# A three-layer graph kernel: store order in the mean layer, the loads and clears of the front part, and the padding tiles of the last chunk

## The edit

In "sage" the stores of `node_h` and `node_z` of chunk n are issued in that chunk's own turn, behind the load of the next `node_in`, and not one turn later. In the front part the edge loads of 97 rows become loads of 96 rows and of one, and the clear of `acc` goes from GpSimd to ScalarE and VectorE in four parts. In all three stages the last chunk's five tiles of padding alone are not gathered, and the counts that wait for rows follow. In the attention stages VectorE waits for `rescaled` ahead of `attend`.

```diff
+REAL = -(-(EDGES - (NCH - 1) * CE) // P)
+MISSING = [(CT - REAL) * (k == (NCH - 1) % SLOTS) for k in range(SLOTS)]
...
+        EVEN = whole // 16 * 16
+        CUT = ACC_TILES // 4 * AW
...
             def _(pool):
-                pool.wait_ge(s_ev, EDGE_STEPS + 2)
-                pool.wait_ge(s_eT, 2 * CT + 1)
-                pool.wait_ge(s_estore, 48)
-                pool.wait_ge(s_pen, 16 * HEADS)
-                pool.memset(accf, 0.0).then_inc(s_xz, 1)
...
-                    sp.dma_start(d_i[0:whole, 1:CE + 1], dst[0:whole * CE].rearrange("(c e) -> c e", e=CE)).then_inc(s_eload, 16)
+                    sp.dma_start(d_i[0:EVEN, 1:CE + 1], dst[0:EVEN * CE].rearrange("(c e) -> c e", e=CE)).then_inc(s_eload, 16)
+                    sp.dma_start(d_i[EVEN:whole, 1:CE + 1], dst[EVEN * CE:whole * CE]
+                                 .rearrange("(c e) -> c e", e=CE)).then_inc(s_eload, 16)
...
             def _(act):
+                def cleared(part):
+                    nc.scalar.activation(accf[:, part * CUT:(part + 1) * CUT], zero_c[:, 0:1].broadcast_to([P, CUT]),
+                                         ACT.Copy).then_inc(s_xz, 1)
                 for i in range(HALVES):
+                    if i in (10, 12):
+                        if i == 10:
+                            act.wait_ge(s_eT, 2 * CT + 1)
+                            act.wait_ge(s_ev, EDGE_STEPS + 2)
+                            act.wait_ge(s_estore, 48)
+                            act.wait_ge(s_pen, 16 * HEADS)
+                        cleared((i - 10) // 2)
...
             def _(dve):
                 for i in range(8, HALVES):
+                    if i == 10:
+                        ...
+                        V.memset(accf[:, 2 * CUT:3 * CUT], 0.0).then_inc(s_xz, 1)
+                    if i == 12:
+                        V.memset(accf[:, 3 * CUT:], 0.0).then_inc(s_xz, 1)
                     half_stats(i)
...
+            def rows_in(g, c, left):
+                return 16 * CT * (g.use + c // SLOTS) + 16 * (CT if left else REAL)
...
-            def attend(dve, n, tiles):
+            def attend(dve, n, tiles, tail=False):
                 V = nc.vector
+                if not tail:
+                    dve.wait_ge(s["rescaled"], n + 1)
+                    dve.sem_inc(dve_turn, 1)
...
-                        def node_moves(n, first=False, last=False):
-                            if first:
-                                tiles = slot_tiles(sp, 0, 2 * PAIRS)
-                            else:
-                                tiles = slot_tiles(sp, PAIRS * n - PAIRS, (2 if last else 3) * PAIRS)
-                                h_z_store(sp, n - 1, tiles[0:PAIRS])
-                                tiles = tiles[PAIRS:]
+                        def node_moves(n, last=False):
+                            tiles = slot_tiles(sp, PAIRS * n, (1 if last else 2) * PAIRS)
                             x1_store(sp, n, tiles[0:PAIRS])
                             sp.wait_ge(s["node_xout"], 16 * PAIRS * n + 16 * PAIRS)
                             if not last:
                                 x1_load(sp, tiles[PAIRS:])
+                            h_z_store(sp, n, tiles[0:PAIRS])
...
-                        def gather(g, c, peeled):
+                        def gather(g, c, peeled, real=CT):
...
-                                for t in range(q * QT, q * QT + QT):
+                                for t in range(q * QT, min(q * QT + QT, real)):
                                     pool.indirect_dma_start(
...
                         for c in range(TAIL):
-                            gather(at(pool, ITER), c, False)
+                            gather(at(pool, ITER), c, False, REAL if c + 1 == TAIL else CT)
```

More of the change, by code:

```diff
@@ L65 @@
 DONE = NT - PAIRS
-assert TAIL >= 2 and TAIL % SLOTS == NCH % SLOTS and UNROLL * QUADS % SB == 0 and UNROLL * QUADS % BANKS == 0 and NCH == NT and NT == NG * GROUP and NCH == EDGES // CE + 1 <= P and EDGES % QE and PAD_NODE >= NODES
+REAL = -(-(EDGES - (NCH - 1) * CE) // P)
+MISSING = [(CT - REAL) * (k == (NCH - 1) % SLOTS) for k in range(SLOTS)]
+assert 0 < REAL <= CT and TAIL >= 2 and TAIL % SLOTS == NCH % SLOTS and UNROLL * QUADS % SB == 0 and UNROLL * QUADS % BANKS == 0 and NCH == NT and NT == NG * GROUP and NCH == EDGES // CE + 1 <= P and EDGES % QE and PAD_NODE >= NODES
 @dataclass
@@ L392, in edge_loads @@
                         sp.dma_start(d_most, dst[EDGES - 1:EDGES].unsqueeze(0).broadcast_to([NCH, 1])).then_inc(s_eload, 16)
-                    sp.dma_start(d_i[0:whole, 1:CE + 1], dst[0:whole * CE].rearrange("(c e) -> c e", e=CE)).then_inc(s_eload, 16)
+                    sp.dma_start(d_i[0:EVEN, 1:CE + 1], dst[0:EVEN * CE].rearrange("(c e) -> c e", e=CE)).then_inc(s_eload, 16)
+                    sp.dma_start(d_i[EVEN:whole, 1:CE + 1], dst[EVEN * CE:whole * CE]
+                                 .rearrange("(c e) -> c e", e=CE)).then_inc(s_eload, 16)
                     sp.dma_start(d_i[whole:whole + 1, 0:rest + 1],
                                  dst[whole * CE - 1:EDGES].unsqueeze(0)).then_inc(s_eload, 16)
-                    sp.dma_start(s_i[0:whole, :], src[0:whole * CE].rearrange("(c e) -> c e", e=CE)).then_inc(s_eload, 16)
+                    sp.dma_start(s_i[0:EVEN, :], src[0:EVEN * CE].rearrange("(c e) -> c e", e=CE)).then_inc(s_eload, 16)
+                    sp.dma_start(s_i[EVEN:whole, :], src[EVEN * CE:whole * CE]
+                                 .rearrange("(c e) -> c e", e=CE)).then_inc(s_eload, 16)
                     sp.dma_start(s_i[whole:whole + 1, 0:rest], src[whole * CE:EDGES].unsqueeze(0)).then_inc(s_eload, 16)
@@ L451, in _ @@
                         between[i]()
-                sp.wait_ge(s_xz, 1)
+                sp.wait_ge(s_xz, 4)
                 for tab in (x1_tab, hin_tab):
@@ L544, in _ @@
                                       sq.rearrange("p (h t) -> p h t", h=HEADS)[:, :, 0])
-                dve.wait_ge(s_eload, 112)
+                dve.wait_ge(s_eload, 144)
                 step = [0]
@@ L667, in _ @@
                 for i in range(8, HALVES):
+                    if i == 10:
+                        dve.wait_ge(s_eT, 2 * CT + 1)
+                        dve.wait_ge(s_ev, EDGE_STEPS + 2)
+                        dve.wait_ge(s_estore, 48)
+                        dve.wait_ge(s_pen, 16 * HEADS)
+                        V.memset(accf[:, 2 * CUT:3 * CUT], 0.0).then_inc(s_xz, 1)
+                    if i == 12:
+                        V.memset(accf[:, 3 * CUT:], 0.0).then_inc(s_xz, 1)
                     half_stats(i)
@@ L1078, in _ @@
                             if not gat and c >= SLOTS:
-                                node_moves(c - SLOTS, first=(c == SLOTS))
+                                node_moves(c - SLOTS)
                             if gat and c >= 2:
@@ L1107, in _ @@
                                 node_moves(n, last=(n + 1 == NCH))
-                            h_z_store(sp, NCH - 1, slot_tiles(sp, PAIRS * (NCH - 1), PAIRS))
                             node_stored(sp, NCH)
@@ L1286, in _, with quad @@
                         z = at(pe, 0)
-                        def quad(g, c, q, nth, between=None):
+                        def quad(g, c, q, nth, between=None, left=2):
                             n = g.n + c
@@ L1297, in quad @@
                             else:
-                                pe.wait_ge(s["rows"][k], 16 * CT * (g.use + c // SLOTS) + 16 * CT)
+                                pe.wait_ge(s["rows"][k], rows_in(g, c, left))
                             if nth is None or nth * QUADS + q >= BANKS:
@@ L1398, in chunk @@
                             ahead = gat and left >= 2
-                            quad(g, c, 0, nth)
+                            quad(g, c, 0, nth, left=left)
                             if not gat:
@@ L1407, in chunk @@
                                 h1_transposes(pe, g.n + (c - 1))
-                            quad(g, c, 1, nth)
+                            quad(g, c, 1, nth, left=left)
                             if not gat and nth != 0:
@@ L1418, in chunk @@
                                 tile_ends(n + 1)
-                            quad(g, c, 2, nth, (lambda: carry_rows(n + 1)) if more else None)
+                            quad(g, c, 2, nth, (lambda: carry_rows(n + 1)) if more else None, left)
                             if not gat:
@@ L1425, in chunk @@
                                 er_products(g2, c2, 0, nth2)
-                            quad(g, c, 3, nth, (lambda: w_cols(n + 1, None if nth == 0 else MOVED * n)) if more else None)
+                            quad(g, c, 3, nth, (lambda: w_cols(n + 1, None if nth == 0 else MOVED * n)) if more else None, left)
                             if not gat:
@@ L1519, in scans, with pack_el @@
                                                  ALU.add, ALU.max).then_inc(s[done_b], 1)
-                        def pack_el(g, c):
```

(11 more changed lines are left out.)

## The program it belongs to

```python
h = relu(layernorm(x))
# layer 0: mean over incoming edges
mean = segment_sum(h[src], dst) / max(deg, 1)[:, None]
x = x + h @ W_self.T + b_self + mean @ W_neigh.T
h = relu(layernorm(x))
# layers 1 and 2: attention with 4 heads of 64, twice
z = (h @ W).reshape(n, 4, 64)
el, er = sum(z * al, -1), sum(z * ar, -1)
e = leaky_relu(el[src] + er[dst], 0.2)
alpha = segment_softmax(e, dst)
h = elu(segment_sum(z[src] * alpha, dst) + h + b)
# end
out = x + h
```

## Baseline

| what | value |
|---|---|
| time, median of 3 (lowest, highest) | 6689.53 us (6681.51, 6690.01) |
| profiled execution: its own time, its span | 6686.42 us, 6684.5 us |
| busy: PE, DVE, ACT, POOL | 74%, 64%, 58%, 69% |
| 0 to 230 us (front): POOL busy, granted clock | 23.95 us, 1.00 |
| 230 to 2498 us (about "sage") | 1505.17 us, 0.80 |
| 2498 to 4590 us (about "gat0") | 1505.02 us, 0.97 |
| 4590 to 6684 us (about "gat1") | 1545.41 us, 0.91 |

### Its profile

The page is one execution under the profiler, slowest core; times in us unless marked ns, Lnnn a source line. Parts: engine busy times, 40 slices in busy tenths (PEclk is TensorE's granted clock), DMA queues, the critical chain, the costliest instruction groups (busy, mean ns, idle before and its releaser), DMA issues. The chain is left out here.

```text
span 6684.5 us, 118960 instructions
## 1 busy us (share of the span) xinstructions
PE 4921.5 (74%) x24993; PEld 3856.0 (58%) x24993; DVE 4272.9 (64%) x12481; ACT 3860.7 (58%) x10736; POOL 4579.6 (69%) x4731
## 2 busy tenths in 40 slices
PE   1366666666666666888888888886888888888886
PEld 0255555555555555666666666664666666666664
DVE  4333343333333345888788878874888888888887
ACT  1444444444444435777777777764666666666664
POOL 1477666666666646777777777773777777777774
PEclk9977887778777787999999999997999999999998
DMA  4555555555555544555555555553555555555554
GB/s 144 158 170 162 157 155 158 154 151 153 154 158 156 153 123 115 151 149 149 151 150 149 149 151 150 149 148 87 147 145 144 145 147 147 147 145 146 146 145 113
DMA packets 657343, 980.53 MB, mean 147 GB/s; under 512 B 174523, under 2 KB 505914, under 8 KB 656444
## 3 DMA queue, kind: packets, MB, share of 16 engines
q0 software_dynamic: 225792, 629.71, 35.0%
q1 hardware_dynamic: 431238, 347.99, 16.5%
HBM read 788.14 MB, written 189.07 MB: 146 GB/s over the span
## 5 line engine op out<-in xcount | busy, mean ns | idle before, releaser
L1131 POOL DMA_INDIRECT slots<-z_tab,rec x3136 | 3048.8, 972 | 965.2 <-issue 932.1
L1304 PE MATMUL pair<-slots,onehot 128*128 128x260 f32 (+1 forms) x9408 | 2633.2, 422 | 156.8 <-DMA slots<-h_tab,rec 121.9
L1304 PEld LDWEIGHTS pair<-slots,onehot 128*128 128x128 f32 x9408 | 1842.6, 206 | 515.6 <-issue 247.5
L1164 ACT ACTIVATE onehot<-lanes,rec 128x128 f32<-128x128 f32 x4704 | 1495.1, 389 | 1046.6 <-PE pair L1304 1034.6
L1131 POOL DMA_INDIRECT slots<-h_tab,rec x1568 | 1505.2, 960 | 702.2 <-issue 443.1
L1488 DVE SCALAR_TENSOR_TENSOR acc<-pair,rec,acc 128x260 f32 (+1 forms) x2352 | 1030.6, 478 | 953.8 <-PE pair L1304 888.7
L1595 DVE TENSOR_TENSOR slots<-slots,ps_w 128x1040 f32<-128x1040 f32 x784 | 941.5, 1222 | 84.7 <-PE ps_w L1381 72.2
L1352 PE MATMUL ps_x<-w_self_neigh,er_x 128*64 128x128 f32 x6272 | 840.7, 284 | 87.8 <-ACT w_self_neigh L1176 87.4
L1167 ACT ACTIVATE onehot<-onehot,one_c 128x512 f32<-128x512 f32 x1176 | 848.7, 722 | 38.2
L1352 PEld LDWEIGHTS ps_x<-w_self_neigh,er_x 128*64 128x64 f32 x6272 | 695.2, 141 | 207.3 <-ACT w_self_neigh L1176 165.9
L827 PE MATMUL pair<-ident,er_x 128*128 128x128 f32 x396 | 109.7, 432 | 757.3 <-ACT er_x L786 757.3
(11 more groups left out here) (222 smaller groups left out, 5649.4 us busy)
## 6 DMA issues: line engine op xcount, KB each, us to landing
z_tab<-node_z SPq DMA_DIRECT2D x396, 132.0 KB
node_in<-hin_tab SPq DMA_DIRECT2D x398, 128.0 KB
slots<-z_tab,rec POOLq DMA_INDIRECT x3136
node_lhs<-x_tab SPq DMA_DIRECT2D x200, 128.0 KB
out<-wz SPq DMA_DIRECT2D x199, 128.0 KB
node_in<-x_tab SPq DMA_DIRECT2D x198, 128.0 KB
x_tab<-node_in SPq DMA_DIRECT2D x198, 128.0 KB, 2.3
hin_tab<-er_x SPq DMA_DIRECT2D x198, 128.0 KB
```

The source lines that it names most:

```text
L1131: pool.indirect_dma_start(slots[:, k, t, 0:width], None, table, bass.IndirectOffsetOnAxis(ap=rec[:, c, t:t + 1], axis=0),).then_inc(s["row ...
L1164: nc.scalar.activation(onehot[:, b, t, :], lanes[:, :], ACT.Abs, bias=rec_f[:, c, col:col + 1]).then_inc(s["wz0"], 1)
L1304: last = T.matmul(banks[(QUADS * c + q) % BANKS][:, 0:cols_in], onehot[:, b, t, :], slots[:, k, q * QT + t, 0:cols_in], start=(t == 0), st ...
```

## Timing with the edit

Faster: a run takes 5.5% less time than it did.

The changed kernel takes 6320.65 us (median of 4 runs, 6320.39 to 6324.62), against 6687.83 us for the kernel before on the same chip: a ratio of 0.9454, with an interval of 0.9437 to 0.947. In the profiled executions the span fell from 6684.5 to 6322.7 us, 361.8 us.

The account below looks back on a forecast made before the run. The prediction took the mean stage as held by ScalarE's store wait, then paced by GpSimd's gathers. Its sum was 6689.5 - 265 (mean stage) - 67 (front) - 3 (attention) = 6354 us, 8 in 10 between 6315 and 6430.

Parts of the forecast that it names:

- ScalarE waited about 6 us a chunk: Mean stage: ScalarE waits about 6 us per chunk for the previous chunk's node_h store; without it the chain needs about 17 us.
- GpSimd's gathers would then set the pace: Mean stage: with the wait gone, gathers at 1.24 us each bound a chunk at 19.9 us.
- 265 us: Mean stage: total gain forecast, from 240 us of GpSimd's wait, about 20 us of drain and 6 us of gathers.
- 240 us of GpSimd's wait: Mean stage: 240 us of GpSimd's 255.5 us wait for TensorE was to be gained.
- 20 us of a shorter drain: End of the mean stage: about 20 us gained, with TensorE estimated to lag by one chunk.
- 6 us of five gathers: Mean stage: leaving out five gathers was to save 6 us.
- 61.65 us wait for edge loads of 97 rows: Front part: VectorE's 61.65 us idle for slow 97-row loads was to fall to about 9 us with 96 rows and one.
- a cast, put at 0.5 us: Front part: VectorE's 0.5 us cast takes 21.46 us during GpSimd's clear of acc; moving the clear was to end that.
- the 7 us that the moved clears were to cost: Front part: the clears on ScalarE and VectorE were to cost some 7 us back.
- the front was to give 67 us: Front part: net gain of 67 us from faster edge loads and the moved clear, after the clears' cost.
- The prediction gave them 3 us: Attention stages: gathers run ahead of other engines, so leaving five out gives 3 us in all; the added wait follows finished work.
- The opposite case: Mean stage: SyncE issues loads late, adding a store's 4 us to each of 98 chunks, about 7015 us; chance of slower 0.02.

## Afterwards

### Why the prediction was right, and where its terms were off

**Main cause: one wait in the mean stage.** The prediction said that ScalarE waited about 6 us a chunk for the late store of the previous chunk's normalised rows (`node_h`), that the new order would take this wait away, and that GpSimd's gathers would then set the pace. All three held. ScalarE's wait for that store, 604.0 us over the stage, is gone. Its group before and after (count, busy us and mean ns, idle us and what ended it):

```profile
L786 ACT ACTIVATE er_x<-node_in,node_nbias,node_rstd 128x256 f32<-128x256 f32 x198 | 108.0, 592 | 605.4 <-DMA hin_tab<-er_x 604.0
...
L813 ACT ACTIVATE er_x<-node_in,node_nbias,node_rstd 128x256 f32<-128x256 f32 x198 | 108.0, 592 | 49.9 <-DVE node_nbias L903 49.9
```

GpSimd's wait for TensorE fell from 255.5 to 3.7 us; a chunk takes 20.4 us and not 22.8 us. The cause is this wait: with the old store order put back alone the kernel took 6593.12 us, 272.5 us more than the changed one. With the old order for the store of `node_z`, as many bytes stored and nothing waiting for a store of `node_h`, it took 6324.71 us. So what cost the time was that ScalarE waited for that store to land, and not SyncE's late turn as such.

**Its size.** The prediction gave 265 us, from 240 us of GpSimd's wait, 20 us of a shorter drain and 6 us of five gathers. The stage gave 265.1 us, but in other parts: 232.1 us up to the last gather, the five gathers among them, and 33.0 us behind it. That the total agrees so closely is luck: two errors cancel, and with the old order the stage took 2270.8 to 2285.7 us in three traces. The drain, what is left behind the last gather, was set too low. As the prediction took it, TensorE is now about one chunk behind when the last gather ends (34.05 us up to the memset behind the loop); but before it had 11 of its quads, nearly three chunks, still to begin (67.05 us). Part of GpSimd's wait was also not to be had: the profile's "issue" time between gathers rose from 443.1 to 472.3 us, since every gather that had followed a wait still needs its 0.30 us.

**Where it stops.** Only about 2.4 us of the 6 us a chunk became time. The rest turned into a new wait of TensorE: between 300 and 2000 us it waits 433 us for gathered rows, where in the kernel before it waited 581 us for the rows that ScalarE writes behind the store. The gain ends where the next engine is full: 16 gathers at 1.26 us are 20.2 us.

**The front part.** The prediction read two things from VectorE's rows: the 61.65 us wait for edge loads of 97 rows, to fall to about 9 us (it is 7.00 us), and a cast, put at 0.5 us (it is 0.36 us), that took 21.46 us beside GpSimd's clear of `acc`. Both were right and independent. With the loads split alone the first gather came 54.1 us earlier, with the clear moved alone 21.6 us, and with both 75.4 us. The step that failed here is the 7 us that the moved clears were to cost. The two waits shrank by 75.75 us together and the first gather moved by 75.4 us, so the clears cost next to nothing: they lie ahead of waits for loads of `x` (the front was to give 67 us).

The Trainium skill's page "SBUF — State Buffer", section "A bandwidth-pool intuition that's wrong (but worth ruling out)", states that GpSimd and a two-port VectorE instruction do not run at the same time, one fully blocks. The traces agree in that an instruction of VectorE was held to the end of the clear: the cast for 21.46 us in the kernel before, and one or both of the two instructions behind it, 22.33 us together, in the kernel with the loads split alone. That these are two-port instructions no run here shows. For the loads, the Trainium skill's page "DMA: Bandwidth & Descriptors", section "Why a DMA increments its semaphore by 16 and not by 1", states that a DMA runs on the largest number of engines, up to 16, that divides the slowest dimension of both sides. 97 is prime, and the trace agrees: 27 GB/s in most slices between 15 and 75 us of the kernel before, with the 16 engines under a tenth busy, where the changed one, with 96 rows and one, has 245 GB/s on average between 12 and 23 us.

**The attention stages.** The prediction gave them 3 us, on the reading that the gathers run ahead of the other engines there and that five fewer change nothing. This step failed: the second of them became 20.6 us shorter. An engine that idles for hardly anything but issue is not ahead of the others, it sets their pace. In that stage of the kernel before GpSimd waited 6.1 us for TensorE and 6.4 us for a record, and its 1568 gathers fill 2022.6 of 2060.1 us. VectorE's waits in the kernel before, between 4590 and 6640 us, say the same (tile and line that waited, for what, us in total, times, longest us); the prediction did not use this row:

```profile
DVE soft L1526 <- DMA slots<-z_tab,rec: 99.2, 53, 3.6
```

VectorE waited 53 times for gathered rows in the 98 chunks. So fewer gathers shorten the stage; five at 1.29 us (2022.6 us over 1568) are 6.4 us, an estimate. With all 16 tiles gathered again the kernel took 6335.23 us, 10 to 15 us more than the changed one over three stages (14.6 us by time, 9.9 us by span), of which 1.7 to 4.9 us lie in this stage, by which of the three traces with 11 tiles and the changed attention stages it is compared with.

The rest of the 20.6 us comes with shorter gathers: their mean in that stage fell from 985 to 976 ns, about 15 us over 1563 of them. This goes with the new wait in front of `attend`, and not with the number of tiles. The four traces without the wait, one of them with 11 tiles, have a mean of 981 to 985 ns in this stage and 958 to 960 ns in the first attention stage; the four with it, one of them with 16 tiles, have 976 to 977 ns and 965 to 967 ns. Taken out of the changed kernel alone, it brings the means back to 981 and 960 ns. So the wait shortens the gathers of one stage and lengthens those of the other, and as a whole it costs nothing: without it 6320.36 us. In the first attention stage the longer gathers took back what the five fewer gave; it became only 1.5 us shorter. Why the wait changes what a gather takes is open.

**The sum.** 6354 us was forecast and 6320.65 us measured, 33 us lower: about 19 us in the attention stages, 8 us in the front part, and most of the rest because the medians differ by more (367.2 us) than the profiled spans (361.8 us), from which these terms are read. The opposite case, SyncE parked on the tail of `node_z` and late with the next loads, did not come: GpSimd's waits for a record in the mean stage are 3.7 us, as against 3.6 us before.

### What to carry to other kernels

Where one engine waits for a store to land before it may overwrite a buffer, look at where that store stands in the issuing queue, and whether it can go out as soon as its data is ready; here that cost nothing that shows, and the trace named the pair, the waiting ReLU and the store. Then count the gain only up to the next engine's full pace (here GpSimd's 1.26 us a gather) and not by the length of the wait. An instruction that takes tens of times its usual duration may be held by another engine's long instruction at the same time; look at what that engine does in just this stretch before looking at the instruction.

### What the runs showed of the hardware

- What a gather takes on GpSimd hardly changes with the length of its rows or the load on the DMA engines here. 128 rows of 256 elements take 957 ns and 128 rows of 264 elements 971 ns, each with 0.30 us to the next; the two attention stages of the kernel before, both with 264 elements, lie further apart (959 and 985 ns). The mean stage's traffic rose from 154 to 174 GB/s when the waits went, and its gathers did not slow down (960 ns before).
- A clear of 6500 columns takes 5.47 us as a VectorE memset and 5.60 us as a ScalarE copy of a broadcast zero; GpSimd took 21.77 us for all 26,000, about the same a column. What made it dear was that it held VectorE.
- With GpSimd's clear at another moment the hold fell on other VectorE instructions, the two behind the cast, and again lasted to the clear's end. Not every instruction was held: in the kernel before two small ones (128x7) ran in 0.20 and 0.17 us just behind the recorded start of the clear at 140.83 us, and only the cast at 141.34 us stood until 162.80 us.
